# VectorE reads the tiles of A from SBUF instead of from a PSUM copy in the first hop

**Profile.** How to read it: one execution, slowest core, us unless ns; L and a number is a source line. 1 busy time by engine, 2 the same in 40 slices (tenths; PEclk the granted TensorE clock), 3 DMA queues, 4 the chain that set the end, 5 groups by cost and what they waited for, 6 DMA issues and landing times.

```text
span 975.7 us, 13469 instructions
## 1 busy us (share of the span) xinstructions
PE 961.9 (99%) x4296; PEld 795.0 (81%) x4296; DVE 777.9 (80%) x1290; ACT 629.1 (64%) x1070; POOL 612.4 (63%) x417
## 2 busy tenths in 40 slices
PE   9999999989999999899999999999999999999998
PEld 7888888778788888788888888888888888888887
DVE  6889798768878877798768877878997778778875
ACT  5899977486776877556565555555555556565652
POOL 3335699989999985654357275666993472274250
PEclk9999999999999999999999999999999999999999
DMA  6999976766745865852344224546653233324433
GB/s 175 293 252 283 278 286 225 256 259 212 282 152 206 310 240 176 320 194 87 106 142 135 92 97 174 179 177 241 235 165 115 92 103 132 106 89 149 173 130 129
DMA packets 57878, 181.69 MB, mean 186 GB/s; under 512 B 5968, under 2 KB 5968, under 8 KB 55248
## 3 DMA queue, kind: packets, MB, share of 16 engines
q1 hardware_dynamic: 48592, 155.67, 47.7%
q10 hardware_dynamic: 9216, 25.17, 6.6%
HBM read 136.77 MB, written 44.04 MB: 185 GB/s over the span
## 4 chain that ended last, share of the span: by engine, by line
PE 95%; DVE 2%; POOL 1%; DMA 1%; issue 1%; ACT 1%; POOLq 0%; ACTq 0%; DVEq 0%
PE ps_proj L786 28%; PE ps_proj L787 28%; PE ps_proj L788 28%; PE ps_proj L759 3%; PE ps_proj L761 3%; PE ps_proj L760 3%; PE ps_turn L742 1%; DVE a_lo L958 1%; PE ps_proj L793 1%; DMA u_blocks<-panels 1%; DVE u_blocks L986 1%; POOL a_raw L683 0%; POOL r_sum L706 0%; ACT a_hi L849 0%; DVE a_raw L948 0%
## 5 line engine op out<-in xcount | busy, mean ns | idle before, releaser
L786 PE MATMUL ps_proj<-r_ring,a_hi 128*128 128x512 f32 x1248 | 486.9, 390 | 8.3 <-DVE a_lo L958 8.3
L787 PE MATMUL ps_proj<-r_ring,a_hi 128*128 128x512 f32 x1248 | 486.1, 390 | 0.0
L788 PE MATMUL ps_proj<-r_ring,a_lo 128*128 128x512 f32 x1248 | 486.0, 389 | 0.0
L986 DVE TENSOR_TENSOR u_blocks<-u_blocks,ps_proj 128x512 f32<-128x512 f32 x444 | 292.9, 684 | 124.5 <-PE ps_proj L788 123.9
L849 ACT ACTIVATE a_hi<-a_raw 128x1024 fp32r<-128x1024 f32 x138 | 146.4, 1061 | 267.2 <-PE ps_proj L788 262.4
L706 POOL TENSOR_TENSOR r_sum<-u_blocks 128x512 f32<-128x512 f32 x180 | 247.6, 1393 | 112.1 <-ACT r_ring L871 110.6
L786 PEld LDWEIGHTS ps_proj<-r_ring,a_hi 128*128 128x128 f32 x1248 | 234.6, 188 | 59.2 <-DVE a_lo L958 10.4
L787 PEld LDWEIGHTS ps_proj<-r_ring,a_hi 128*128 128x128 f32 x1248 | 234.7, 188 | 48.6
L788 PEld LDWEIGHTS ps_proj<-r_ring,a_lo 128*128 128x128 f32 x1248 | 234.7, 188 | 48.6
L964 DVE TENSOR_TENSOR r_ring<-ps_turn,r_ring 128x512 fp32r<-128x512 f32 x308 | 197.5, 681 | 1.2 <-ACT r_ring L871 1.1
L958 DVE TENSOR_TENSOR a_lo<-a_raw,a_hi 128x1024 fp32r<-128x1024 f32 x105 | 142.2, 1354 | 24.2 <-ACT a_hi L849 24.0
(11 more groups left out here) (47 smaller groups left out, 600.1 us busy)
## 6 DMA issues: line engine op xcount, KB each, us to landing
a_raw<-panels SPq DMA_DIRECT2D x95, 512.0 KB, 3.6
a_raw<-a_sums SPq DMA_DIRECT2D x64, 512.0 KB, 3.2
u_blocks<-panels SPq DMA_DIRECT2D x33, 512.0 KB, 5.2
y_spill<-a_raw SPq DMA_DIRECT2D x32, 512.0 KB, 4.4
u_blocks<-y_spill SPq DMA_DIRECT2D x16, 1024.0 KB, 7.5
a_sums<-a_raw ACTq DMA_DIRECT2D x20, 512.0 KB, 4.5
a_raw<-x_units SPq DMA_DIRECT2D x32, 256.0 KB, 3.6
out<-u_blocks ACTq DMA_DIRECT2D x32, 256.0 KB, 2.3
```

The costliest lines, as they stand in the source:

```text
L786: nc.tensor.matmul(bank, hi, u_lo, start=j == 0 and not more, stop=False, skip_group_check=more)
L787: nc.tensor.matmul(bank, hi, u_hi, start=False, stop=False, skip_group_check=more)
L788: last = nc.tensor.matmul(bank, lo, u_hi, start=False, stop=j == QB - 1, skip_group_check=more)
L986: last = nc.vector.tensor_tensor(to, to, ps_hop[e % QB], ALU.add if into[b] > 0 else ALU.subtract)
```

**Timings so far.**

| | before |
|---|---|
| median of 3 runs | 980.44 us (978.44 to 981.64) |
| the profiled execution | 977.5 us, span 975.7 us |
| TensorE matmul busy | 961.9 us (99%) |
| VectorE busy | 777.9 us (80%) |
| ScalarE busy | 629.1 us (64%) |
| GpSimd busy | 612.4 us (63%) |
| mean DMA rate | 186 GB/s |

**Task.**

```python
h = jnp.maximum(_layernorm(x, axis=-1), 0.0)          # x: (8, 2048, 128) f32
# three hops with the same matrix, used twice (adj0 = adj1 = adj, 2048 x 2048 f32)
def step(carry, _):
    nxt = jnp.einsum('ij,bjc->bic', adj, carry)
    return (nxt, nxt)
_, xs = lax.scan(step, h, None, length=3)
# h, adj h, adj^2 h, adj^3 h, each times its (128, 128) weight, and the sum
y = jnp.einsum('bnik,iok->bno', x_all, weight_1)       # k = 7 terms
out = x + y
```

**Modification.** In steps 1 to 51 ScalarE no longer copies the raw tile of A to `ps_left`, two banks of PSUM. With the copy go its waits: step 1 waited for all projections to be taken out of PSUM, and each later one for the low part of the step before. VectorE takes the low part of every step from the tile in SBUF, as it already did in the two later hops and in step 0. The copies of the right side to `ps_right` stay.

```diff
-        ps_left = ps_proj[:, 0:2, :].rearrange("p v w -> p (v w)")
         ps_right = ps_turn
...
-        def left_by_psum(t):
-
-            return 0 < t < NP * SP
...
                 else:
                     wait_landed(act, split_tile(t))
-                if left_by_psum(t):
-                    if t == 1:
-                        act.wait_ge(kept, (HB - 1) * UNITS)
-                        act.wait_ge(placed, UNITS)
-                    else:
-                        act.wait_ge(a_ready, t)
-                    nc.scalar.activation(ps_left, raw, ACT.Copy)
                 if t >= 2:
                     wait_step(act, t - 2)
                 nc.scalar.activation(a_hi[:, t % 2, :], raw, ACT.Copy).then_inc(a_hi_ready, 1)
...
             def left_lo(t):
-                raw = ps_left if left_by_psum(t) else a_tile(split_tile(t))
+                raw = a_tile(split_tile(t))
                 dve.wait_ge(a_hi_ready, t + 1)
                 nc.vector.tensor_tensor(a_lo[:, t % 2, :], raw, a_hi[:, t % 2, :].bitcast(F32), ALU.subtract
                                         ).then_inc(a_ready, 1)
```

**Estimate beforehand.** TensorE paces the first hop with GpSimd nearly as full; 26 us pushed onto TensorE, plus 1, less 2 for removed copies, gave about 25 us slower: 1005 us, range 990 to 1020.

**After the run.** Slower: a run takes 2.8% more time than it did.

| | before | after |
|---|---|---|
| median of 4 runs | 979.44 us (977.06 to 981.64) | 1007.40 us (1006.97 to 1008.32) |
| span of the profiled execution | 975.7 us | 1005.3 us |
| matmul busy; TensorE's wait for a_lo (L786, L781) | 961.9; 8.3 us | 973.0; 26.1 us |
| GpSimd busy | 612.4 us | 657.9 us |
| VectorE busy | 777.9 us | 814.7 us |

The changed kernel is slower: the ratio is 1.0276, 95% interval 1.0256 to 1.0297, 28.0 us by the medians. The two spans differ by 29.6 us: 17.8 us of longer waits for a_lo (the tile with the low part of A) and 11.1 us of slower matmuls (973.0 - 961.9) make up 28.9 of them.

The account below looks back on a forecast made before the run.

Parts of the forecast that it names:

- the subtraction and GpSimd's instructions exclude one another: VectorE's subtraction for a_lo, both operands in SBUF, takes turns with GpSimd, costing GpSimd 0.8 to 1.1 us each.
- 26 us are pushed onto TensorE from 150 to 330 us: First hop: about 32 steps cost GpSimd 32 us against 6.4 us idle, so some 26 us reach TensorE.
- all of it is waiting: First hop: the loss was counted as GpSimd time pushed onto TensorE, some 26 us, with no term for the clock.
- from 330 to 400 us nothing more is lost: End of the first hop: 13 steps add 13 us of GpSimd time against 14 us idle, so no further loss.
- VectorE's own waits fit in its idle fifth: VectorE's waits for its turn, about 1 us in each step, fit in the fifth of its time it is idle.
- the removed copies give back 2 us: Of the 1.0 us ScalarE copies, only two or three inside starved chains count: about 2 us gained.
- The strongest way to the other side: GpSimd's work mostly leads its readers, so turns cost little and the shorter ScalarE chain shows: 977 us; faster had 0.05.

**Why the prediction was right, and which terms were off.**

The main cause is that VectorE's subtraction for the low part of A, once both its inputs lie in SBUF, takes turns with GpSimd's instructions, and that GpSimd had no time to give in the first hop, where it was busy 173.6 of 180 us. The changed kernel took 1007.4 us where 979.4 were measured before, and 1005 had been predicted. With only the source of the read changed and the ScalarE copies kept it took 33 us more than before; with only the copies gone it took 4.4 us less. With GpSimd given 39 us of extra work and VectorE still reading PSUM it took 21 us more; with GpSimd's sums of tiles of A cut to half their width in the changed kernel the loss was gone, at 967.3 us.

- That the subtraction and GpSimd's instructions exclude one another, at 0.8 to 1.1 us of GpSimd time each: right. GpSimd's busy time rose from 612.4 to 657.9 us, 0.89 us for each of the 51 steps; the sum used 1.0.
- That 26 us are pushed onto TensorE from 150 to 330 us: right in kind, a little too large. TensorE started 88 matmuls fewer in that stretch, about 20 us of work at full clock.
- That all of it is waiting: the prediction had no term for the clock. TensorE's waits for the low parts grew by 17.8 us in the whole kernel, and 11.1 us of the longer span are slower matmuls. Behind the long stalls the granted clock (the clock that TensorE is allowed, 1.00 being 2.4 GHz) was 0.50 for some microseconds, and its mean over the kernel fell from 0.998 to 0.986.
- That from 330 to 400 us nothing more is lost, since GpSimd had 14 us to spare there: wrong. TensorE fell behind by another 20 matmuls, 4.5 us, up to 400 us, and by 17 more, 3.8 us, up to 435. Of the 14 us that GpSimd was idle in this stretch of the kernel before, 9.7 were spent waiting for tiles of A to be loaded. The changed kernel came into the stretch 20 us late, with GpSimd busy all the time (69.5 of 70 us), and its first hop went on beyond 400 us.
- That VectorE's own waits fit in its idle fifth: wrong. The subtraction went from 1.22 to 1.98 us in the first hop. An addition of 0.68 us put ahead of it, with GpSimd left alone, cost 8.3 us. VectorE is idle a fifth of the time, but where GpSimd's sum of tiles comes late, VectorE has stood idle waiting for it, and what it does from there to the low part, turns included, holds up TensorE.
- That the removed copies give back 2 us: right in kind, too small. With the copies gone alone the time fell by 4.4 us.
- The strongest way to the other side was that much of GpSimd's work has lead enough and the turns cost it little. With GpSimd's time 39 us longer and no turns the kernel took 21 us more, so there is little lead in the first hop. In the two later hops, where VectorE has read SBUF all along, GpSimd is busy about half the time and nothing was lost: TensorE was busy 265.0 of 265.0 us from 435 us on.

That the total came within 3 us is in part luck: 26 us were too many for the one stretch by about 6, and the 8 us lost after it had been put at nothing.

Extra work on both engines together, with the reads from PSUM and the copies kept, cost 33.8 us; GpSimd's busy time rose by 48 us and VectorE's by 24. Changing the source with the copies kept cost 33.2 us, with 45 and 31 us. So the delays of the two engines account for the loss within a few us, and no other cost of reading SBUF is needed. What stays open is how much of the 11 us at the lower clock would have been spent waiting for GpSimd anyway: no run kept TensorE's clock up through the stalls.

**What to carry to other kernels.**

A copy that looks like waste can be there to keep an operand out of SBUF: ScalarE's 1.0 us copy to PSUM bought 0.9 us of GpSimd and 0.8 us of VectorE, and ScalarE had time to spare (busy 128 of 180 us from 150 to 330 us). Before moving a two-input VectorE instruction to SBUF, look at how busy GpSimd is in that stretch, not in the whole kernel: it was 96% full from 150 to 330 us of the kernel before and 63% over the span, and only the first figure told of the loss. Price a stall of TensorE with the matmuls behind it too: here each microsecond of added waiting came with about 0.6 us of slower matmuls (11.1 for 17.8), and with 0.5 to 1.0 us in the kernels with extra work.

**What was not expected of the hardware.**

The clock's part. TensorE does the same 4296 matmuls in every kernel run here, and still its busy time moved with its waits: +7.2 us for +15.0 of waiting with GpSimd's work longer, +4.5 for +4.3 with VectorE's work longer, +12.6 for +24.8 with both, and -3.4 for -7.3 with GpSimd relieved. The Trainium skill, "TensorE: Matmul & The Clock Gate", section "HAM oscillation — how this bites in real kernels", describes matmuls at the lower clock after a long wait for data; the trace agrees, with a granted clock of 0.50 behind the 6.8 us stall.

The place of the operand costs VectorE nothing by itself; only the meeting with GpSimd does. The timeline of the kernel before, in the second hop, where VectorE reads SBUF and GpSimd starts its next sum 1.09 us later:

```profile
478.59 1.23 DVE L958 TENSOR_TENSOR a_lo<-a_raw,a_hi 128x1024 fp32r<-128x1024 f32 x1 [0.39 <-ACT a_hi L849]
...
479.68 2.55 POOL L706 TENSOR_TENSOR r_sum<-u_blocks 128x512 f32<-128x512 f32 x2 [2.90 <-ACT r_ring L871]
```

With GpSimd idle for all but its last 0.14 us, the subtraction took 1.23 us from SBUF, where it took 1.22 from PSUM in the first hop.
